# A graph layer in software-pipelined steps: work dealt anew to the 13 slots of a step

### What is the reference?

```python
h_i = broadcast(x[:, :, None, :]); h_j = broadcast(x[:, None, :, :])
h_mod = einsum('bnme,ed->bnmd', concat([h_i, h_j], -1), W_pre) + b_pre
deg = adj.sum(-1)
deg_safe = maximum(deg, 1.0)[..., None]
mean = einsum('bnm,bnmd->bnd', adj, h_mod) / deg_safe
var  = relu(einsum('bnm,bnmd->bnd', adj, h_mod * h_mod) / deg_safe - mean * mean)
std = sqrt(var + EPS)
mx = max(where(adj > 0, h_mod, -1e9), axis=2)
mn = min(where(adj > 0, h_mod,  1e9), axis=2)
m = concat([mean, mx, mn, std], -1)
log_deg = log(deg + 1.0)[..., None]
m_all = concat([m, m * (log_deg / 4.86), m * (4.86 / maximum(log_deg, EPS))], -1)
out = layernorm(x + concat([x, m_all], -1) @ W_post + b_post)
```

### What was edited?

The slots are dealt out anew, on TensorE and on ScalarE alike. The neighbour sums move from slot 1 of the step after to slot 6 of the batch's own step; the six pairs of output matmuls go from slots 3 and 4 to slots 7, 8 and 9; the adjacency transposes go from slot 0 to slot 10 of the step before. The seven table transposes of a batch go from slots 4 and 6 to 11 to slots 3, 4, 11 and 12 and to slots 0, 1 and 2 of the next step. The table steps on VectorE begin one slot earlier, and both folds stand in slot 0. `ps_a` now holds sums and output, `ps_b` the transposed x. GpSimd does both table parts at the start of the next step, once the folds are done, instead of one at the end of the step and one at the start of the next. The degree trees run in halves over eight steps instead of whole over four, and the first batch's degrees are computed from its own adjacency tile.

```diff
-T_SLOTS = (4, 6, 7, 8, 9, 10, 11)
-TAB_SLOTS = (6, 7, 8, 9, 10, 11)
+T_SLOTS = (3, 4, 11, 12)
+T_LATE = (0, 1, 2)
+Z_SLOTS = (7, 8, 9)
+ADJ_SLOT = 10
+TAB_SLOTS = (5, 6, 7, 8, 9, 10)
...
 TREE_FIRST = 2
+TREE_PARTS = 2
 TREE = 8
+SECOND_LOG = TREE_FIRST + TREE_PARTS * (B // CH - DVE_CHUNKS)
...
             def adj_transposes(b, c):
                 wait(pe, s_adj[c % 2], half(b, c))
-                wait(pe, s_pq, b)
-                wait(pe, s_tabT, TFILLS * (b - 1))
+                wait(pe, s_uv, b)
+                wait(pe, s_z, b - 3)
...
             def x_transposes(b, c):
                 wait(pe, s_x[c % 2], half(b, c))
-                wait(pe, s_adjT, b + 1)
+                wait(pe, s_msT, b - 1)
+                wait(pe, s_tab, TAB * b)
                 pe.sem_inc(s_go_x, 1)
                 for t in range(H):
-                    last = pe.transpose(ps_a[0:D, t * P:(t + 1) * P], x_in[c % 2][:, t, :], ident[:])
+                    last = pe.transpose(ps_b[0:D, t * P:(t + 1) * P], x_in[c % 2][:, t, :], ident[:])
                 last.then_inc(s_xT_ps, 1)
 
             def q_rows(b, c):
                 wait(pe, s_xT, b + 1)
-                wait(pe, s_uv, b)
-                wait(pe, s_z, b - 2)
                 pe.matmul(ps_b[:, 0:H * PAD], w_qq[:], xT[c % 4][0:D].rearrange("d t m -> d (t m)"),
                           start=True, stop=True).then_inc(s_q_ps, 1)
 
             def pq_nodes(b, c):
                 wait(pe, s_xT, b + 1)
-                wait(pe, s_tabT, TFILLS * (b - 1) + 1)
+                wait(pe, s_adjT, b + 1)
+                wait(pe, s_tabT, TFILLS * (b - 1) + 2)
...
-            def table_transposes(b, c, f, has):
+            def table_transposes(b, c, f):
                 wait(pe, s_lower, H * b + (1 if 4 * (f + 1) <= RH else H))
-                if "P" in has:
-                    if f == 0:
-                        wait(pe, s_xT, b + 2)
-                    elif f == 1:
-                        wait(pe, s_pq, b + 2)
-                wait(pe, s_tabT, TFILLS * b + f - (1 if at(b, 0) else 0))
-                to = table_ps(b, f)
+                if f == 0:
+                    wait(pe, s_adjT, min(b + 2, B))
+                elif f == 2:
+                    wait(pe, s_adjT, min(b + 3, B))
+                    wait(pe, s_z, b - 1)
+                wait(pe, s_tabT, TFILLS * b + f)
+                to = ps_a
...
             def neighbour_sums(b, c):
                 wait(pe, s_adjT, b + 1)
                 wait(pe, s_pq, b + 1)
-                wait(pe, s_tab, TAB * (b + 1))
-                wait(pe, s_msT, b)
                 for t in range(H):
                     for k in range(H):
-                        last = pe.matmul(ps_b[:, t * P:(t + 1) * P], adjT[c % 2][:, k, t * P:(t + 1) * P],
+                        last = pe.matmul(ps_a[:, t * P:(t + 1) * P], adjT[c % 2][:, k, t * P:(t + 1) * P],
...
-            def z_nodes(b, c, t, has):
-
-                if t == 0:
+            def z_nodes(b, c, part):
+
+                if part == 0:
                     wait(pe, s_z, b)
-                    wait(pe, s_msT, min(b + 2, B) if isinstance(b, int) else b + 2)
-                    if "Q" in has:
-                        wait(pe, s_uv, b + 3)
-                zt = ps_b[:, t * J * D:(t + 1) * J * D]
-                pe.matmul(zt, xT[c % 4][:, t, 0:P], w_x[:].rearrange("d j o -> d (j o)"), start=True, stop=False)
-                pe.matmul(zt, msT[c % 4][:, t, :], w_ms[:].rearrange("d j o -> d (j o)"), start=False, stop=False)
-                if t == 0:
+                    wait(pe, s_uv, min(b + 4, B))
+                    wait(pe, s_tabT, min(TFILLS * (b + 2) + 2, TFILLS * B))
+                    wait(pe, s_msT, b + 1)
+                if part == 1:
                     wait(pe, s_fold, 2 * (b + 1))
-                last = pe.matmul(zt, best[c % 2][:, t * P:(t + 1) * P], w_mx[:].rearrange("d j o -> d (j o)"),
-                                 start=False, stop=True)
-                if t == H - 1:
+                for i in (2 * part, 2 * part + 1):
+                    t, k = i // 3, i % 3
+                    lhsT, w = ((xT[c % 4][:, t, 0:P], w_x), (msT[c % 4][:, t, :], w_ms),
+                               (best[c % 2][:, t * P:(t + 1) * P], w_mx))[k]
+                    last = pe.matmul(ps_a[:, t * J * D:(t + 1) * J * D], lhsT, w[:].rearrange("d j o -> d (j o)"),
+                                     start=k == 0, stop=k == 2)
+                if part == len(Z_SLOTS) - 1:
...
                 for f in range(FILLS):
                     if "M" in has:
                         look_up(m, c - 2, f)
-                    if "M" in has and f == 0:
-                        ms_transposes(m, c - 2, has)
-                    if "P" in has and f == 6:
-                        q_rows(p, c)
-                    if "Q" in has and f in T_SLOTS:
-                        table_transposes(q, c - 1, T_SLOTS.index(f), has)
                     if "Q" in has and f == 0:
                         wait(pe, s_mask, s)
                     if "Q" in has:
                         hot_rows(q, c - 1, f)
-                    if "Q" in has and f == 1:
-                        neighbour_sums(q, c - 1)
-                    if "P" in has and f == 0:
-                        adj_transposes(p, c)
+                    if "M" in has and f in T_LATE:
+                        table_transposes(m, c - 2, len(T_SLOTS) + T_LATE.index(f))
+                    if "M" in has and f == 0:
+                        ms_transposes(m, c - 2, has)
                     if "P" in has and f == 2:
                         x_transposes(p, c)
+                    if "Q" in has and f in T_SLOTS:
+                        table_transposes(q, c - 1, T_SLOTS.index(f))
+                    if "P" in has and f == 4:
+                        q_rows(p, c)
                     if "P" in has and f == 5:
                         pq_nodes(p, c)
-                    if "Z" in has and f in (3, 4):
-                        z_nodes(n, c - 3, f - 3, has)
+                    if "P" in has and f == 6:
+                        neighbour_sums(p, c)
+                    if "Z" in has and f in Z_SLOTS:
+                        z_nodes(n, c - 3, Z_SLOTS.index(f))
+                    if f == ADJ_SLOT and s + 1 < B:
+                        adj_transposes(s + 1, c + 1)
...
+            adj_transposes(0, 0)
...
                         logs(H * CH * DVE_CHUNKS, H * B, DEG_ALL)
                     if "M" in has and f == 0:
                         start_acc(m, c - 2)
+                    if "Q" in has:
+                        hot_copy(q, c - 1, f)
+                    if "M" in has and f in T_LATE:
+                        tableT_copy(m, c - 2, len(T_SLOTS) + T_LATE.index(f))
+                    if "M" in has and f == 0:
                         msT_copy(m, c - 2)
-                    if "P" in has and f == 0:
-                        adjT_copy(p, c)
-                    if "Q" in has and f == 1:
-                        if at(s, 1):
-                            act.wait_ge(s_deg, DEG_FIRST)
-                        if at(s, 5):
-                            act.wait_ge(s_deg, DEG_SECOND)
-                        uv_copy(q, c - 1)
+                    if "P" in has and f == 2:
+                        xT_copy(p, c)
                     if "Q" in has and f in T_SLOTS:
                         tableT_copy(q, c - 1, T_SLOTS.index(f))
-                    if "Q" in has:
-                        hot_copy(q, c - 1, f)
-                    if "P" in has and f == 2:
-                        xT_copy(p, c)
-                    if "Z" in has and f == 4:
-                        z_copy(n, c - 3)
                     if "P" in has and f == 5:
                         pq_copy(p, c)
                         if at(s, 0):
                             convert_signs()
+                    if "P" in has and f == 6:
+                        if at(s, 0):
+                            act.wait_ge(s_deg, DEG_FIRST)
+                        if at(s, 1):
+                            act.wait_ge(s_deg, DEG_CHUNK)
+                        if at(s, 4):
+                            act.wait_ge(s_deg, DEG_SECOND)
+                        uv_copy(p, c)
                     if "Y" in has and f == 8:
                         square_sums(o, c - 4)
-                    if "Q" in has and f == 11:
+                        norm_root(o, c - 4)
+                    if "Z" in has and f == Z_SLOTS[-1]:
+                        z_copy(n, c - 3)
+                    if f == ADJ_SLOT and s + 1 < B:
+                        adjT_copy(s + 1, c + 1)
+                    if "Q" in has and f == FILLS - 1:
                         std_root(q, c - 1)
-                    if "Y" in has and f == 9:
-                        norm_root(o, c - 4)
 
             act.wait_ge(s_fill, FILLED - 1)
+            adjT_copy(0, 0)
...
+            def degree_first():
+                dve.wait_ge(s_adj[0], 16)
```

(107 more changed lines are left out.)

### Where does the old version spend its time?

One profiled execution on the slowest core, in us unless ns is written; L12 is line 12 of the kernel. 1 busy time (PEld: TensorE's weight loads), 2 busy tenths in 40 slices (PEclk: granted clock), 3 DMA queues, 4 the chain that ended last, 5 costly groups with the idle time before them and its releaser, 6 DMA issues.

```text
span 654.8 us, 13469 instructions
## 1 busy us (share of the span) xinstructions
PE 579.2 (88%) x4419; PEld 413.3 (63%) x4419; DVE 597.7 (91%) x713; ACT 518.5 (79%) x1130; POOL 457.0 (70%) x625
## 2 busy tenths in 40 slices
PE   4788999988999999999999999999999999999874
PEld 2556666665666666666666666666666666666653
DVE  2789999998999999999999999999999999999984
ACT  3668888888888888888888888888888888888831
POOL 3848989977567876766678767666786676668711
PEclk9679899998999999999999999999999999999975
DMA  7542002000000000000000000000000000000000
GB/s 228 187 150 73 29 5 89 26 26 25 22 10 21 26 25 26 25 26 21 6 26 26 26 26 25 25 21 6 25 27 26 26 25 25 6 2 6 5 5 13
DMA packets 20119, 23.12 MB, mean 35 GB/s; under 512 B 3412, under 2 KB 11732, under 8 KB 20052
## 3 DMA queue, kind: packets, MB, share of 16 engines
q1 hardware_dynamic: 20052, 22.26, 11.1%
HBM read 20.15 MB, written 2.10 MB: 34 GB/s over the span
## 4 chain that ended last, share of the span: by engine, by line
PE 51%; DVE 38%; issue 8%; ACT 2%; SPq 1%; DMA 0%; POOL 0%; DVEq 0%; POOLq 0%
DVE acc L629 33%; PE ps_main L400 16%; PE ps_hot L353 9%; PE ps_a L367 5%; PE ps_b L379 4%; PE ps_b L425 3%; PE ps_b L421 3%; PE ps_b L422 3%; PE ps_a L347 2%; PE ps_b L340 2%; DVE table L619 2%; PE ps_a L324 2%; PE ps_b L410 1%; DVE deg L652 1%; PE ps_a L333 1%
## 5 line engine op out<-in xcount | busy, mean ns | idle before, releaser
L629 DVE TENSOR_TENSOR acc<-ps_main,acc 128x1024 f32<-128x1024 f32 x384 | 468.4, 1220 | 30.8 <-PE ps_main L400 16.6
L496 ACT ACTIVATE hot<-ps_hot,hot_bias 128x512 fp32r<-128x512 f32 x416 | 282.1, 688 | 8.6 <-PE ps_hot L353 8.6
L400 PE MATMUL ps_main<-hot,tableT 64*128 64x256 f32 x1664 | 213.2, 336 | 29.0 <-DVE acc L629 23.5
L400 PEld LDWEIGHTS ps_main<-hot,tableT 64*128 64x128 f32 x1664 | 126.9, 189 | 115.2 <-issue 57.9
L502 ACT ACTIVATE tableT<-ps_a 128x512 fp32r<-128x512 f32 (+1 forms) x221 | 125.1, 566 | 57.4 <-PE ps_a L367 50.2
L353 PE MATMUL ps_hot<-mask,sign 128*128 128x256 bf16 x832 | 166.9, 283 | 1.4 <-ACT sign L559 0.7
L787 POOL TENSOR_TENSOR parts<-table,parts 128x832 fp32r<-128x832 f32 x64 | 134.5, 2101 | 5.2
L367 PE MATMUL ps_a<-ident_r,parts 128*128 128x128 f32 x820 | 109.2, 254 | 25.0 <-ACT tableT L502 11.5
L367 PEld LDWEIGHTS ps_a<-ident_r,parts 128*128 128x128 f32 x820 | 82.8, 141 | 67.4 <-issue 62.0
L805 POOL TENSOR_TENSOR result<-y_out,rstd 128x128 f32<-128x128 f32 x32 | 12.8, 399 | 124.8 <-DVE rstd L646 124.8
L619 DVE TENSOR_TENSOR table<-table,ps_b 128x52 f32<-128x52 f32 (+2 forms) x192 | 82.9, 433 | 15.8 <-PE ps_b L340 15.5
(11 more groups left out here) (89 smaller groups left out, 638.8 us busy)
## 6 DMA issues: line engine op xcount, KB each, us to landing
adj_in<-in_adj_dram SPq DMA_DIRECT2D x32, 256.0 KB, 2.7
adj_all<-in_adj_dram SPq DMA_DIRECT2D x8, 1024.0 KB, 5.4
x_in<-in_x_dram SPq DMA_DIRECT2D x32, 64.0 KB, 1.8
out_dram<-result SPq DMA_DIRECT2D x32, 64.0 KB, 1.5
sign_f<-in_sign_dram SPq DMA_DIRECT2D x1, 832.0 KB, 4.4
w_ms<-in_L_gnn_W_post_dram SPq DMA_DIRECT2D x2, 48.0 KB
w_mx<-in_L_gnn_W_post_dram SPq DMA_DIRECT2D x2, 48.0 KB
w_fold<-in_L_gnn_W_post_dram SPq DMA_DIRECT2D x2, 48.0 KB
```

The lines of the kernel that those rows point to most:

```text
L400: last = pe.matmul(ps_main[(c + f) % 2][:, j, r % 2, :], tableT[c % 2][rows, r, :], hot[c % 2][rows, r, :], start=True, stop=True)
L496: nc.scalar.activation(hot[c % 2][:, 2 * f:2 * f + 2, :], ps_hot[(c + f) % 2][:], ACT.Relu, bias=hot_bias[:, 0:1]).then_inc(s_hot, 1)
L629: nc.vector.tensor_tensor(a, ps_main[(c + r) % 2][:], a, ALU.max).then_inc(s_acc, 1)
```

### What were the times without the change?

| | |
|---|---|
| Time, median of 3 runs | 656.91 us (654.82 to 657.86) |
| Profiled execution, own time | 656.63 us |
| Its span | 654.8 us |
| VectorE (DVE) busy | 597.7 us, 91% |
| TensorE matmul (PE) busy | 579.2 us, 88% |
| ScalarE (ACT) busy | 518.5 us, 79% |
| GpSimd (POOL) busy | 457.0 us, 70% |
| VectorE maxima of the rounds (L629) | 384 x 1220 ns |
| Chain that ended last | PE 51%, DVE 38%, issue 8%, ACT 2% |

### What happened to the run time?

Run time went up by 8.6%.

The changed kernel takes 714.1 us (median of 4, 710.7 to 714.3) where the kernel before takes 657.1 us: 1.086 times as long, 95% interval 1.082 to 1.090. It is 57 us slower; 17 us faster were forecast.

What follows compares the result with a forecast made beforehand. TensorE (slots 0 to 6) and VectorE (from slot 7) were taken to bound a step in turn. The early-half and fold savings, partly overlapping, gave 0.5 to 0.6 us a step, 17 us over 32 batches: 657 - 17 = 640 us, range 626 to 659.

Steps and rivals of the forecast that it cites:

- sum of TensorE's work: TensorE, slots 0 to 6: transposes and six output pairs out, three table transposes in; 1.05 us shorter, late half as much longer.
- The strongest way to the other side: Slot 3 waits for GpSimd's parts, begun after the folds: 0.9 us a step lost, 667 us; chance of slower 0.17.
- 65 maxima in 100 us: VectorE, steady part: 12 maxima in each step, so a step takes 18.5 us.
- the 0.6 us: VectorE's second fold, run before GpSimd's table parts: 1047 ns mean, 415 ns shortest, up to 0.6 us a step back.

### Why was the prediction wrong?

The changed kernel is 57 us slower than the one before (714.1 against 657.1 us), and a gain of 17 us had been forecast. Two things cost the time.

**GpSimd's order in the steps with a degree tree cost 27 us; it is the largest single cause, and a run shows it.** The change put the half trees behind the norm's last multiplication, which waits for VectorE's `rstd` at the end of a step (6.8 us of idling). The tree's 4.6 us then came ahead of the next step's table parts, TensorE stood 2.0 us for them in slot 3, and behind each such wait its granted clock fell to 1.2 GHz for a while (0.85 of full speed on average from 100 to 200 us). Six such steps took 24.6 us each. With the tree and the norm swapped and nothing else, they took 20.1 us, the clock from 100 to 200 us was 1.00, and the kernel took 687.1 instead of 714.1 us. How the 4.5 us of a step divide between wait and clock was not measured apart. The prediction counted a step in the even part of the run and never looked at the steps with trees, though it had the new order before it.

**A step of 19.74 instead of 18.77 us cost the rest**, 0.97 x 32 = 31 us, which agrees with the 29 us that are left with the swap (687.1 against 657.8 us for the kernel before on the same chip).
- The step of the prediction that failed is its sum of TensorE's work. It took 1.05 us of matmuls out of slots 0 to 6 and called that half 1.05 us shorter, and it put as much into slots 7 to 12 at no cost, because TensorE had slack there. Measured from look-up to look-up, slots 0 to 6 went from 10.94 to 11.25 us, and slots 7 to 12 from 7.83 to 8.48 us. So a third of the 0.97 us arises in the early half and two thirds in the late one.
- In the early half the sum left out what a group of matmuls waits for. The bank `ps_a` now has work in each of the 13 slots, and each new use of it waits until ScalarE has copied out the last. ScalarE's long slot is 0: square root 0.39, start of the maximum 1.02, one-hot copy 0.69, then the table's copy 0.6 us, so that slot 1 stood 0.76 us. TensorE's idle time in this half rose from 0.09 to 1.25 us. With the start cut from 1.02 to 0.21 us the step fell from 19.74 to 19.32 us.
- In the late half the slack was there, 1.29 us of idling, and 0.11 us of it are left. But TensorE's busy time rose by 1.83 us where 1.05 us had been added. Part of this is waiting that the modelled durations hide: the table transposes of slot 12 start 0.50 us behind the one-hot matmuls, those of slot 3, which find the bank free, 0.14 us behind. No run changes this half alone, so how its 0.65 us divide between work and waits for the bank is open. It stood at 8.48 us with the start cut short, and with start and table parts cut short.
- The strongest way to the other side that was named, table parts that begin only after the folds, was priced at 0.9 us a step as if it bound at once. In the steady step of the changed kernel it did not: the part was ready 0.2 us before TensorE, late from slot 1, came to it. Only with the start cut did slot 3 wait for it, 0.36 us. With the parts cut as well the step was 18.99 us. These two cuts take away work that the kernel before had too, so they show what the early half waits for, and are no terms of a sum that makes up the 0.97 us.
- The order within a slot, one-hot rows ahead of table transposes, was suspected: turning it back moved the step by 0.1 us, and the time not at all (688.9 against 687.1 us).
- A smaller slip: 65 maxima in 100 us give a step of 18.5 us only because the count is rounded; it measured 18.77 us.

**What was right, and worth nothing by itself.** The second fold, apart from GpSimd's parts, takes 0.42 us where it took 1.05. When GpSimd no longer waited for the folds, it took 1.99 us and the kernel 710.0 instead of 687.1 us; the longer step explains 5 of these 23 us, and the rest came with dips of the clock whose cause is open. The Trainium skill, GPSIMD Engine Reference, section 1 (Specifications), says that GpSimd shares its SBUF interfaces with VectorE and contends with VectorE instructions that have two SBUF inputs. The trace agrees: the fold, with two SBUF inputs, is slowed, while the maximum that reads PSUM and SBUF stays at 1.22 us in both runs. But the 0.6 us came back on an engine that was no longer what a step waits for: VectorE's idle time before its maxima rose from 4.2 to 10.2 us in 100 us.

### What carries over to other kernels?

When work is dealt out to slots, give each shared buffer and each in-order queue a row of its own beside the matmul engine: with a single PSUM bank used in every slot, the copy-out engine's longest slot became a stall of the matmul engine here. Don't take idle time of an engine for room: 1.29 us of it did not hold 1.05 us of added matmuls. Don't queue independent work behind an instruction that waits for the end of the step; put what has its inputs first. Look at the odd steps (here eight of 36 hold a tree) apart from the steady ones before giving a total, because waits of TensorE there can also take its clock, as the 2.0 us ones did here.

### What did the runs show of the hardware?

- A wait of 2.0 us on TensorE, once in each step of a stretch, went with a granted clock of 0.85 on average over 100 us; with that wait gone and the same work in each step it was 1.00. In the steady steps waits of 0.76 us did not lower it.
- VectorE's 256-column maximum of two SBUF inputs took 0.42 us alone, 1.05 us in the mean beside GpSimd in the kernel before, and 1.99 us in the run without the wait for the folds, where GpSimd's float32 subtraction over 832 columns ran beside 1.7 us of it; the subtraction itself went from 1.96 to 2.4 us.
